# Attention scores as products of 64 rows, two heads side by side in the array

### Which function is being tuned?

```python
def _attn(x, ctx, wq, wk, wv, wo, bo, heads):
    ...
    sim = jnp.einsum('bhid,bhjd->bhij', q, k) * scale
    a = jax.nn.softmax(sim, axis=-1)
    out = jnp.einsum('bhij,bhjd->bhid', a, v)
    out = out.transpose(0, 2, 1, 3).reshape(b, n, heads * dh)
    return out @ wo + bo
h1 = _ln(x, n1_g, n1_b)
x = _attn(h1, h1, q1, k1, v1, o1_w, o1_b, heads) + x
h2 = _ln(x, n2_g, n2_b)
x = _attn(h2, context, q2, k2, v2, o2_w, o2_b, heads) + x
h3 = _ln(x, n3_g, n3_b)
proj = h3 @ ff_w1 + ff_b1
a, g = jnp.split(proj, 2, axis=-1)
ff = a * jax.nn.gelu(g, approximate=False) @ ff_w2 + ff_b2
return ff + x
```

### What was edited?

A score product now contracts only its own head's rows, 48 for the maxima and 50 for the steps, at partitions 0 or 64. Heads 0 and 1 of a pair are issued one behind the other, in different row halves of the array, into different banks. The queries have no zeros any more: the two heads of a pair share one tile `QS`, half as large as before, and the zeroing of `QS`, the two zero rows in DRAM and their six stores are gone. Units are issued in pairs; a pair waits for both of its banks before its first product. A step waits for both of its banks `pr` before its first product, and its order is now pair by pair instead of bank by bank. The plan counts 0.20 instead of 0.44 for the scores of a step, and takes up to four units a slot instead of three. The wait for the rows of ones moves from the first unit to the first step.

```diff
-SCORES, WEIGH, UNIT, REDUCE, EXPONENTIALS = 0.44, 0.27, 0.00, 0.49, 0.94
+SCORES, WEIGH, UNIT, REDUCE, EXPONENTIALS = 0.20, 0.27, 0.00, 0.49, 0.94
...
-OPEN_LENGTH, MOST_UNITS = 1.6, 3
+OPEN_LENGTH, MOST_UNITS = 1.6, 4
...
-                slot.units.append((q.n, unit_at[q.n]))
-                unit_at[q.n] += 1
-                pe, dve = pe + UNIT, dve + REDUCE
+                slot.units += [(q.n, unit_at[q.n]), (q.n, unit_at[q.n] + 1)]
+                unit_at[q.n] += 2
+                pe, dve = pe + UNIT, dve + 2 * REDUCE
...
-        QS = sb("QS", [P, QUERY_SLOTS, 2, HG // 2, TQ], F32R)
+        QS = sb("QS", [P, QUERY_SLOTS, HG // 2, TQ], F32R)
...
-        def score_rows(q, h, n0, cols):
-            return KS[:, h // 2, q.at + n0:q.at + n0 + cols], QS[:, q.slot, h % 2, h // 2, :]
+        def score_rows(q, h, n0, cols, rows):
+
+            own = slice(ROWS * (h % 2), ROWS * (h % 2) + rows)
+            return KS[own, h // 2, q.at + n0:q.at + n0 + cols], QS[own, q.slot, h // 2, :]
...
-            sp.wait_ge(queries_zero, 2)
-            zeros = QS[0:SCORE - DATA, 0, 0, 0, :].bitcast(F32).rearrange("r (o n) -> r o n", o=1)
-            for s in ("q1", "q2"):
-                for i in range(N):
-                    sp.dma_start(scr[s, i][:, DATA:SCORE, :].rearrange("h r n -> r h n"),
-                                 zeros.to_broadcast([SCORE - DATA, H, TQ])).then_inc(scratch_zero, 16)
...
-            v.memset(QS[:, :, :, :, :].bitcast(F32), 0.0).then_inc(queries_zero, 1)
...
-            def unit(no):
+            def unit_pair(no):
+
                 n, u = UNIT_ORDER[no]
...
-                gone = owner_gone("unit", no)
-                if gone:
-                    pe.wait_ge(*gone)
-                keys, queries = score_rows(q, h, first, last - first)
-                mm(pd[no % PD][:, 0:last - first], queries[:, t * P:(t + 1) * P], keys, start=True, stop=True
-                   ).then_inc(unit_ready, 1)
+                for e in range(2):
+                    gone = owner_gone("unit", no + e)
+                    if gone:
+                        pe.wait_ge(*gone)
+                for e in range(2):
+                    keys, queries = score_rows(q, h + e, first, last - first, DATA)
+                    mm(pd[(no + e) % PD][:, 0:last - first], queries[:, t * P:(t + 1) * P], keys, start=True, stop=True
+                       ).then_inc(unit_ready, 1)
...
-                for e in range(2):
-                    job = 2 * s + e
-                    if job >= PR:
-                        pe.wait_ge(score_free, job - PR + 1)
-                    for p in range(2):
-                        keys, queries = score_rows(q, 2 * p + e, k * P, m)
+                if 2 * s + 1 >= PR:
+                    pe.wait_ge(score_free, 2 * s + 1 - PR + 1)
+                for p in range(2):
+                    for e in range(2):
+                        job = 2 * s + e
+                        keys, queries = score_rows(q, 2 * p + e, k * P, m, SCORE)
                         ins = mm(pr[job % PR][0:m, p * TQ:(p + 1) * TQ], keys, queries, start=True, stop=True)
-                    ins.then_inc(score_ready, 1)
+                        if p:
+                            ins.then_inc(score_ready, 1)
```

More of the change, by code:

```diff
@@ L548, in blocks_kernel @@
         banks = [pf] + pd
-        scr = {(s, i): nc.dram_tensor(f"scr_{s}_{i}", (H, SCORE, TQ), F32, kind="Internal").ap()
+        scr = {(s, i): nc.dram_tensor(f"scr_{s}_{i}", (H, DATA, TQ), F32, kind="Internal").ap()
                for s in ("q1", "q2") for i in range(N)}
@@ L559, in blocks_kernel @@
         identr_set = sem("identr_set")
-        queries_zero = sem("queries_zero")
-        scratch_zero = sem("scratch_zero")
+        maxima_zero = sem("maxima_zero")
         key_ones = sem("key_ones")
@@ L636, in scratch @@
             return scr[s, layer(s, i) if s[0] == "k" else i]
-        def score_rows(q, h, n0, cols):
-            return KS[:, h // 2, q.at + n0:q.at + n0 + cols], QS[:, q.slot, h % 2, h // 2, :]
+        def score_rows(q, h, n0, cols, rows):
+            own = slice(ROWS * (h % 2), ROWS * (h % 2) + rows)
+            return KS[own, h // 2, q.at + n0:q.at + n0 + cols], QS[own, q.slot, h // 2, :]
         def own_queries(q, e, first, last):
-            return QS[ROWS * e + first:ROWS * e + last, q.slot, e, :, :]
+            return QS[ROWS * e + first:ROWS * e + last, q.slot, :, :]
         def values(q, k, m, h):
@@ L733, in stage_group @@
                     sp.wait_ge(*stored_by(p))
-                if part < 0 and q.n == 0:
-                    sp.wait_ge(scratch_zero, 16 * 2 * N)
                 heads = scratch(splits_for(q, part)[0])[q.g * HG:q.g * HG + HG].rearrange("(p e) r n -> p e r n", e=2)
@@ L739, in stage_group @@
                     if part < 0:
-                        sp.dma_start(own_queries(q, e, 0, SCORE).bitcast(F32), heads[:, e, :, :].rearrange("p r n -> r p n")
+                        sp.dma_start(own_queries(q, e, 0, DATA).bitcast(F32), heads[:, e, :, :].rearrange("p r n -> r p n")
                                      ).then_inc(queries_in[q.slot], 16)
@@ L814, in _ @@
             for e in range(2):
-                sp.dma_start(KS[ROWS * e + DATA:ROWS * e + ROWS, :, :].bitcast(F32),
-                             V["C"][0:ROWS - DATA, 0:columns].rearrange("r (o n) -> r o n", o=1).to_broadcast([ROWS - DATA, 2, columns])
+                sp.dma_start(KS[ROWS * e + DATA:ROWS * e + SCORE, :, :].bitcast(F32),
+                             V["C"][0:SCORE - DATA, 0:columns].rearrange("r (o n) -> r o n", o=1).to_broadcast([SCORE - DATA, 2, columns])
                              ).then_inc(key_ones, 16)
-            sp.wait_ge(queries_zero, 2)
-            zeros = QS[0:SCORE - DATA, 0, 0, 0, :].bitcast(F32).rearrange("r (o n) -> r o n", o=1)
-            for s in ("q1", "q2"):
-                for i in range(N):
-                    sp.dma_start(scr[s, i][:, DATA:SCORE, :].rearrange("h r n -> r h n"),
-                                 zeros.to_broadcast([SCORE - DATA, H, TQ])).then_inc(scratch_zero, 16)
             load_weights("kv2", 0)
@@ L1031, in _ @@
             v = nc.vector
-            v.memset(MS_flat[:, :].bitcast(F32), 0.0).then_inc(queries_zero, 1)
-            v.memset(QS[:, :, :, :, :].bitcast(F32), 0.0).then_inc(queries_zero, 1)
+            v.memset(MS_flat[:, :].bitcast(F32), 0.0).then_inc(maxima_zero, 1)
             dve.wait_ge(consts, CONSTS)
@@ L1127, in minus_maxima @@
                 dve.wait_ge(max_steps, MAX_STEPS * q.n + 1)
+                if q.n == 0:
+                    dve.wait_ge(maxima_zero, 1)
                 by_head = nm[:, :, :].rearrange("q t (p e) -> q e p t", e=2)
@@ L1258, in unit @@
                 first, last = q.parts[c]
-                if no == 0:
-                    pe.wait_ge(key_ones, 32)
                 if u == 0:
@@ L1274, in scores @@
                 m = q.rows[k]
+                if s == 0:
+                    pe.wait_ge(key_ones, 32)
                 if k == 0:
                     pe.wait_ge(max_in[q.n % 2], 32 * (q.n // 2 + 1))
-                for e in range(2):
-                    job = 2 * s + e
-                    if job >= PR:
-                        pe.wait_ge(score_free, job - PR + 1)
-                    for p in range(2):
-                        keys, queries = score_rows(q, 2 * p + e, k * P, m)
+                if 2 * s + 1 >= PR:
[4 more added lines that the diff above has]
+                        keys, queries = score_rows(q, 2 * p + e, k * P, m, SCORE)
                         ins = mm(pr[job % PR][0:m, p * TQ:(p + 1) * TQ], keys, queries, start=True, stop=True)
-                    ins.then_inc(score_ready, 1)
+                        if p:
+                            ins.then_inc(score_ready, 1)
             def weigh(s):
@@ L1309, in _ @@
                     scores(slot.step)
-                for _ in slot.units:
-                    unit(no)
-                    no += 1
+                for _ in range(len(slot.units) // 2):
+                    unit_pair(no)
+                    no += 2
                 for place in slot.places:
```

### What did one profiled run look like?

The page is one execution under the profiler, slowest core; times in us unless marked ns, Lnnn a source line. Parts: engine busy times, 40 slices in busy tenths (PEclk is TensorE's granted clock), DMA queues, the critical chain, the costliest instruction groups (busy, mean ns, idle before and its releaser), DMA issues.

```text
span 864.5 us, 13940 instructions; the slowest of 8 cores (841.1 to 864.5 us)
## 1 busy us (share of the span) xinstructions
PE 787.7 (91%) x4956; PEld 490.9 (57%) x4956; DVE 481.6 (56%) x1029; ACT 383.2 (44%) x750; POOL 128.7 (15%) x192
## 2 busy tenths in 40 slices
PE   4998699978999999899899969998998899999598
PEld 2445366545555656567675538765564466555385
DVE  4066587377877887855661140025834888871311
ACT  2116455513666776556546621112562056668110
POOL 5001011211212222321113020010111000000200
PEclk9999899999999999999899985599999589999569
DMA  9558443471676565576552155346453212212051
GB/s 194 136 177 224 128 151 75 104 202 41 178 188 187 166 171 148 149 207 206 144 142 66 54 158 183 104 132 177 139 117 77 65 39 66 64 36 84 30 168 47
DMA packets 85113, 110.74 MB, mean 128 GB/s; under 512 B 11677, under 2 KB 73790, under 8 KB 84470
## 3 DMA queue, kind: packets, MB, share of 16 engines
q1 hardware_dynamic: 83126, 109.59, 45.7%
q0 software_dynamic: 1920, 0.26, 0.2%
HBM read 69.12 MB, written 35.81 MB: 121 GB/s over the span
## 4 chain that ended last, share of the span: by engine, by line
PE 78%; DVE 10%; DMA 3%; issue 2%; ACT 2%; POOL 2%; SPq 2%; DVEq 0%; POOLq 0%; ACTq 0%
PE pr L1283 18%; PE po L1302 15%; PE pd L1269 12%; PE pd L1238 4%; DVE mxC L1120 4%; PE pf L1190 3%; PE pf L1238 3%; PE pd L1190 3%; PE pf L1209 2%; DMA QS<-scr_q 2%; PE pf L1217 2%; PE pd L1194 2%; PE pd L1249 2%; PE pf L1249 2%; DVE mxS L1120 2%
## 5 line engine op out<-in xcount | busy, mean ns | idle before, releaser
L1005 ACT ACTIVATE ET<-pr 128x512 f32<-128x512 f32 (+1 forms) x510 | 276.8, 595 | 170.5 <-PE pr L1283 164.4
L1120 DVE TENSOR_REDUCE mxC<-pd 128x1 f32<-128x400 f32 (+1 forms) x480 | 244.6, 565 | 68.4 <-PE pd L1269 67.6
L1269 PE MATMUL pd<-KS,QS 128*128 128x400 f32 (+2 forms) x600 | 179.0, 399 | 30.2 <-issue 10.0
L1283 PEld LDWEIGHTS pr<-QS,KS 128*128 128x128 f32 (+1 forms) x1020 | 137.3, 188 | 106.6 <-ACT ET L1005 62.0
L1283 PE MATMUL pr<-QS,KS 128*128 128x256 f32 (+1 forms) x1020 | 190.6, 309 | 1.3 <-ACT ET L1005 1.3
L1302 PE MATMUL po<-ET,V 128*32 128x256 f32 (+1 forms) x2040 | 163.7, 394 | 0.1
L1269 PEld LDWEIGHTS pd<-KS,QS 128*128 128x128 f32 x600 | 107.0, 200 | 59.9 <-DVE mxC L1120 21.6
L1120 DVE TENSOR_REDUCE mxS<-pd 128x1 f32<-128x512 f32 x120 | 75.2, 678 | 25.9 <-PE pd L1269 25.2
L899 POOL DMA_DIRECT2D QS<-MT x60 | 33.5, 559 | 291.4 <-DVE MT L1138 291.4
L1302 PEld LDWEIGHTS po<-ET,V 128*32 128x32 f32 (+1 forms) x2040 | 39.9, 107 | 63.1 <-ACT ET L1005 27.4
L887 POOL TENSOR_TENSOR room<-raw,room 128x384 fp32r<-128x384 f32 x40 | 40.3, 1008 | 160.1 <-ACT room L938 160.0
(11 more groups left out here) (104 smaller groups left out, 724.8 us busy)
## 6 DMA issues: line engine op xcount, KB each, us to landing
room<-parts SPq DMA_DIRECT2D x60, 320.0 KB, 3.2
KS<-scr_k SPq DMA_DIRECT2D x90, 150.0 KB, 3.3
parts<-room SPq DMA_DIRECT2D x40, 256.0 KB, 2.4
raw<-ff_w_dram SPq DMA_DIRECT2D x40, 192.0 KB, 3.1
QS<-scr_q SPq DMA_DIRECT2D x60, 100.0 KB
scr_k<-split SPq DMA_DIRECT2D x12, 400.0 KB
scr_q<-split SPq DMA_DIRECT2D x36, 128.0 KB
KS<-scr_k SPq DMA_DIRECT2D x30, 150.8 KB, 3.1
```

What stands on the lines that cost most here:

```text
L1005: activation(ET[0:q.rows[k], s % 2, e, :], pr[job % PR][0:q.rows[k], :], ACT.Exp).then_inc(score_free, 1)
L1120: v.reduce_max(mx[q.kind][:, t, h, c:c + 1], pd[no % PD][:, 0:last - first], AX_X).then_inc(unit_free, 1)
L1269: mm(pd[no % PD][:, 0:last - first], queries[:, t * P:(t + 1) * P], keys, start=True, stop=True).then_inc(unit_ready, 1)
L1283: ins = mm(pr[job % PR][0:m, p * TQ:(p + 1) * TQ], keys, queries, start=True, stop=True)
```

### How long did it take before?

| | |
|---|---|
| time, median of 2 runs | 871.58 us (864.2 to 878.96) |
| profiled execution, its own time | 866.28 us |
| its span on the slowest core | 864.5 us (cores 841.1 to 864.5) |
| granted TensorE clock, mean of that core | 0.925 |
| TensorE matmul busy | 787.7 us, 91% |
| VectorE busy | 481.6 us, 56% |
| ScalarE busy | 383.2 us, 44% |
| score products for the maxima (L1269) | 600 matmuls, 179.0 us busy |
| score products of the steps (L1283) | 1020 matmuls, 190.6 us busy |
| weighing (L1302) | 2040 matmuls, 163.7 us busy |
| maxima (L1120) | 600 reductions, 319.8 us busy |
| exponentials (L1005) | 510 activations, 276.8 us busy |

### What did the forecast say?

TensorE was taken to bound the kernel where the change acts; 73 us from steps and 64 us from units made 137 us, half arriving, plus a few us from dropped zeroing: 871.6 us to about 800, range 760 to 840.

### Faster or slower?

The kernel now needs 33.9% more time.

The changed kernel takes 1165.5 us (median; 1153.1 to 1194.7) against 869.9 us for the kernel before: ratio 1.3385, 95% interval 1.3308 to 1.3462. The profile after is of an execution with a span of 1157.3 us on the slowest core.

The account below looks back on a forecast made before the run.

Parts of the forecast that it names:

- a step's four score products: TensorE, steps: two row halves overlap, each pair costing one product; 0.28 us saved per step, 73 us over 255 steps.
- the steps' wait for both score banks: Steps' scores: waiting for the first exponential of the step before fits under the second one, in 1.09 us of exponentials.
- The sum: Whole kernel: 137 us of array time saved, half arriving, plus a few us from dropped zeroing; 871.6 - 72, about 800 us.
- the way to the other side: Score products: halves serialised by loads or drains, pairs still waiting; 28 us more, about 898 us; chance of slower 0.04.
- four units per slot: Cross-attention slots: units may move to other slots, so more than 0.24 us of the 0.60 us gone there can count.
- VectorE's maxima: Slot of 1.78 us: maxima take 1.54 us, so only 0.24 us can count before VectorE is full.
- A term that was too large: the units: TensorE, unit products: each pair costs what one did, saving 0.21 us for each of 300 pairs, 64 us.

### Why was the prediction wrong?

(A step makes four score products with keys on the partitions; a unit is one score product made beforehand for the maxima, which VectorE takes. Ratios are to the kernel before.)

**What was right.** TensorE bounded the kernel, and two products in different row halves do overlap. The prediction had a step's four score products take half of 0.57 us, saving 0.28. Measured at full clock, the changed kernel takes 0.34 us for them (155.65 to 155.99), saving 0.23:

```profile
155.65 0.51 PE L1280 MATMUL pr<-QS,KS 50*128 50x256 f32 x4
...
155.99 0.39 PE L1264 MATMUL pd<-KS,QS 48*128 48x512 f32 x2
```

At half clock it is 0.59 us (400.98 to 401.57), while the kernel before needs 1.02 us at half clock:

```profile
95.91 1.22 PE L1283 MATMUL pr<-QS,KS 128*128 128x256 f32 x4
96.93 0.59 PE L1269 MATMUL pd<-KS,QS 128*128 128x512 f32 x1
```

The Trainium skill (TensorEngine Tiling (Array Packing), Theoretical Speedup) gives up to 2x for contractions of up to 64 rows; measured here is 0.57 / 0.34 = 1.7x. Right as well was that the steps' wait for both score banks would fit under the second exponential: with it, and with their new order, the ratio went from 1.1619 to 1.1713, within the intervals, and TensorE waited 4.7 us in all for ScalarE's exponentials.

**The step that failed first: the clock.** The sum took every duration at the clock of the kernel before and had no term for the clock; the way to the other side was seen only in halves that do not overlap, at 28 us. The main cause of the outcome is that with score products of 48 or 50 rows TensorE stays at 1.2 GHz for most of the time: its mean granted clock went from 0.94 to 0.64, and all other products slow down with it. The untouched weighing went from 0.57 to 1.01 us per step. With the row halves alone, in the old plan and with the old waits, the kernel took 1039.4 us instead of 864.0, at a clock of 0.668. In the new schedule, going from 128 rows to the row halves took it from 1018.0 to 1165.5 us and from 0.909 to 0.644.

The traces show in which way. A fall of the clock itself is nothing new: in the kernel before, too, it falls to half when TensorE has stood idle, as after a wait of 3.70 us for queries, and it is back within some us. With the row halves alone it falls after the same wait (3.50 us there) and stays at 0.50 for 205 us, of which TensorE is idle for about 2. Counted over the eight cores of each profiled execution:

| kernel | falls of the clock | mean low stretch after a fall | low time per core |
|---|---|---|---|
| before | 60 | 13 us | 100 us |
| new plan alone, 128 rows | 108 | 12 us | 157 us |
| new plan and waits, 128 rows | 102 | 14 us | 182 us |
| only the units in row halves, 48 rows | 70 | 41 us | 354 us |
| row halves alone, 48 and 50 rows | 73 | 73 us | 670 us |
| row halves filled to 64 rows | 109 | 19 us | 253 us |
| the whole change | 91 | 71 us | 806 us |
| the whole change, products doubled | 112 | 49 us | 686 us |

The new plan and the waits make falls more frequent and leave the low stretches as short as they were; the 48 and 50 rows make them long. The saved array time explains this only in part: with every score product issued twice, the clock was 0.721 and the time 1284.0 us. Mostly it is the rows that a product leaves unused: the same row halves with all 64 rows contracted, the added ones being ones multiplied by zeros, ran at 0.855 and took 904.3 us. The zero padding, which the change removed as waste, was what let the clock come back.

The Trainium skill (TensorE: Matmul & The Clock Gate, HAM oscillation) puts the return to the low clock down to idle gaps of TensorE. The trace agrees for the two falls just told, after 3.50 and 3.70 us of idle time. For how long the clock then stays low, the measurement decides: with next to no gaps it stayed low for 205 us with the row halves, and for about 3 us before.

**The second step that failed: four units per slot.** The prediction counted four units a slot as freedom that would let the saved time arrive, and took VectorE's maxima as a mere ceiling on the gain. The new plan is a cost. A unit's bank comes free only by a maximum on VectorE, there are three banks, and so in a slot of four units TensorE stands still. With 128-row products and the new plan alone the kernel took 957.0 us (ratio 1.1055, about 92 us). With the units' wait for both banks on top it took 1007.7 us (1.1619, about 49 us more). TensorE's idle time for the maxima rose from 10.2 us to 53.0 and 103.2, so it makes 43 of the 92 us and all of the 49. With the steps' wait and order as well it was 1018.0 us (1.1713, about 8 us).

**A term that was too large: the units.** The prediction had a pair of units cost what one did, saving 0.21 us for each of 300 pairs. At full clock a pair ahead of the weighing takes 0.39 us in the changed kernel (344.55 to 344.94) and two units took 0.46 before, so it saves 0.07:

```profile
267.08 0.52 PE L1269 MATMUL pd<-KS,QS 128*128 128x400 f32 x2
267.54 0.63 PE L1302 MATMUL po<-ET,V 65*32 65x256 f32 x8
```

With 0.23 us per step and 0.07 per pair the array time saved at full clock would be some 80 us instead of 137, an estimate from these two slots.

**The sum, as the runs show it.** Of the 870 us before: plan +92, units' wait for both banks +49, steps' wait and order +8, row halves with 48 or 50 rows +145, together 294 us, 1.3385 times the time before. (Each term is a difference of ratios times 870, good to some 10 us.) The array time that the overlap saves is inside the last term and was outweighed there. How much of it would arrive at an unchanged clock was not tried, since no run had overlapping halves at the clock of before. Nor was it measured what the clock takes for its signal; only that more rows in the same places raised it.

### What carries over to other kernels?

When a product contracts fewer rows than the array has, look at the granted clock before counting the saved array time: here 48 and 50 rows in halves of 64 cost 175 us where the halves filled to 64 with zeros cost 34. A short idle moment of TensorE costs more than itself where the clock does not come back after it. Where a consumer frees the banks, do not plan more producers into one slot than there are banks, and do not let the first product of a pair wait for the second one's bank: the new plan, with four units over three banks, cost 92 us, 43 of them in waits for a bank, and the joint wait 49 more. Measure a new layout and a new schedule one at a time: here the layout alone and the plan alone were each a loss, and the joint wait was a further one.

### What did the runs show of the hardware?

- With score products of 48 or 50 rows TensorE, once its clock had fallen, stayed at half clock without being idle: granted clock 0.50 with 100.00 us busy of 100, in a low stretch of 205 us. In the kernel before, the clock was back at 1.00 within about 3 us after the same wait.
- The clock fell about as often before as with the row halves alone (60 and 73 times over the eight cores), but for 13 us on average against 73.
- Filling the halves with rows of ones against zeros, 64 rows instead of 48 or 50, took the granted clock from 0.668 to 0.855.
- Two row halves overlap at either clock: four products of 256 columns in 0.34 us instead of 0.57 at full clock, and in 0.59 instead of 1.02 us at half clock.
- Adding 1620 products to the changed kernel raised its clock, from 0.644 to 0.721, and the added work cost only 119 us.
